# Flamingo block, last stage: mask spread from its turned copy, choices early, gathers moved into the filling tiles

### Which function is being tuned?

```python
x = x + jnp.tanh(g_xattn[0]) * _L0_xattn_ref(_layernorm(x), ctx, ...)
x = x + jnp.tanh(g_ffn[0]) * _L0_ffn_ref(_layernorm(x), ...)       # shared + one routed expert
x = x + jnp.tanh(g_xattn[1]) * _L1_xattn_ref(_layernorm(x), ctx, ...)
x = x + jnp.tanh(g_ffn[1]) * _L1_ffn_ref(_layernorm(x), ...)

def _L1_ffn_ref(hidden_states, router_w, router_b, expert_w, expert_b):
    logits = jnp.einsum('bsh,eh->bse', hidden_states, router_w) + router_b
    routing_weights = jax.nn.softmax(logits, axis=-1)
    _, top_k_indices = jax.lax.top_k(routing_weights, 2)
    mask = jax.nn.one_hot(top_k_indices, 8).sum(axis=-2)
    out = jnp.einsum('bse,ehd,bsd->bsh', mask, expert_w, hidden_states)
    return out + jnp.einsum('bse,eh->bsh', mask, expert_b)
```

### Which lines change?

The spread reads the turned mask: its weights are a 32-row column of an "own row" matrix (1 where the row's number modulo 32 is the expert's), its moving data 32 rows of the turned mask, of alternating row groups (rows 0 to 31, 32 to 63) and alternating PSUM banks. The turn of the mask therefore comes first in TensorE's step, its ScalarE copy first in ScalarE's, and the spread goes behind routing, mixing and both transposes. On VectorE the choice and the mask (`r`) come earlier in the step, between the parts of the statistics, and the second statistics end it. On GpSimd gathers go out at the end of a step, two for each of the first 8 tiles, then three in four steps; four are out ahead instead of three, and the four semaphores of arrival now count whole groups of four tiles.

```diff
--- before.py
+++ after.py
@@ -119,7 +119,7 @@
     LAGS = 6
     REGION = NT * P + P
     SPARE = NS - NT
-    AHEAD = 3
+    AHEAD = 4
 
     with ExitStack() as ctx:
         def sb(name, shape, dt=F32):
@@ -134,10 +134,10 @@
         CV = sb("CV", [P, NT * D])
         VALL = sb("VALL", [P, NT * D])
 
-        CW = [P, P, P, P, E, E, NS, 1, SEQ, TURN * E]
+        CW = [P, P, P, P, E, E, NS, 1, SEQ, TURN * E, 1]
         CO = [sum(CW[:i]) for i in range(len(CW))]
         cst = sb("cst", [P, sum(CW)])
-        identf, upper, ones, decay, exp_no, exp_no8, tile_start, patch_no, place_no, regions = (
+        identf, upper, ones, decay, exp_no, exp_no8, tile_start, patch_no, place_no, regions, row_no = (
             cst[:, o:o + w] for o, w in zip(CO, CW))
         ident16 = sb("ident16", [P, P], F16)
         halfneg = sb("halfneg", [P, 1])
@@ -272,6 +272,7 @@
         picked = sb("picked", [P, 2, 2, E], F16)
         mask1 = sb("mask1", [P, 2, 3 * 32], F16)
         mask1T = sb("mask1T", [3 * 32, 2, P], BF16)
+        own_row = sb("own_row", [P, E], BF16)
         z = vp.rearrange("p s b h c -> p s (b h c)").rearrange("p s (e t) -> p s e t", e=E)
 
         ROWS = E * REGION + SPARE * P
@@ -597,7 +598,7 @@
             def gather(t):
                 pool.indirect_dma_start(out=XN2[:, t, 0:D], out_offset=None, in_=sorted_y,
                                         in_offset=bass.IndirectOffsetOnAxis(ap=places[:, t:t + 1], axis=0))\
-                    .then_inc(y_in[t % 4], 16)
+                    .then_inc(y_in[t // 4 % 4], 16)
 
             pool.wait_ge(places_known, 1)
             for done in stored:
@@ -605,14 +606,16 @@
             for t in range(AHEAD):
                 gather(t)
 
+            def gathered(x):
+
+                return min(AHEAD + 2 * x, AHEAD + 2 * NC + max(x - NC, 0) * 3 // 4, NT)
+
             def last_step(stage):
                 x, v, f, a = (stage(i) for i in (0, 2, 4, 6))
                 if x:
-                    if x.t + AHEAD < NT:
-                        gather(x.t + AHEAD)
                     if x.slot == 0:
                         pool.wait_ge(S["h_added"], Tile(x.quad).done())
-                    pool.wait_ge(y_in[x.slot], 16 * (x.quad + 1))
+                        pool.wait_ge(y_in[x.quad % 4], 64 * (x.quad // 4 + 1))
                     pool.tensor_tensor(X[:, x.cols(D)], X[:, x.cols(D)], XN2[:, x.t, 0:D], ALU.add)\
                         .then_inc(S["l_x2"], 1)
                 if v or a:
@@ -643,6 +646,9 @@
                         pool.wait_ge(S["c_put"], Tile(f.quad).done())
                     pool.tensor_tensor(X[:, f.cols(D)], X[:, f.cols(D)], DP[:, f.cols(D)], ALU.add)\
                         .then_inc(S["l_added"], 1)
+                if x:
+                    for t in range(gathered(x.t), gathered(x.t + 1)):
+                        gather(t)
 
             walk_flat(NT, 12, last_step)
 
@@ -812,6 +818,10 @@
 
             def last_step(stage):
                 l, f, n, b, m = (stage(i) for i in (3, 4, 7, 8, 10))
+                if m:
+                    act.wait_ge(S["l_summed"], m.freed())
+                    act.wait_ge(S["l_mask_turned"], m.done())
+                    nc.scalar.copy(mask1T[:, m.par, :], bank16(0)[0:3 * 32, 512:512 + P]).then_inc(S["l_mask_kept"], 1)
                 if l:
 
                     act.wait_ge(S["l_hnT_done"], l.freed())
@@ -832,10 +842,6 @@
                         act.wait_ge(S["l_masked"], b.freed(back=4))
                     act.wait_ge(S["l_xnT_done"], b.done())
                     nc.scalar.copy(xnT4[:, b.slot, :], PS[:, 2, 0:P]).then_inc(S["l_xnT_kept"], 1)
-                if m:
-                    act.wait_ge(S["l_summed"], m.freed())
-                    act.wait_ge(S["l_mask_turned"], m.done())
-                    nc.scalar.copy(mask1T[:, m.par, :], bank16(0)[0:3 * 32, 512:512 + P]).then_inc(S["l_mask_kept"], 1)
 
             walk(act, NT, 12, last_step, early=filling)
 
@@ -1096,6 +1102,7 @@
 
             def split_router_bias():
 
+                dve.tensor_scalar(own_row[:], exp_no, row_no, None, ALU.is_equal)
                 dve.memset(rbs[:], 0.0).then_inc(bias_ready, 1)
                 dve.tensor_scalar(rb1[:], rb1[:], 1.0 / 32, None, ALU.mult).then_inc(bias_ready, 1)
                 dve.wait_ge(bias_ready, 2)
@@ -1207,60 +1214,59 @@
 
             def last_step(stage):
                 w, a, r, m, o = (stage(i) for i in (1, 6, 9, 10, 12))
+                if r:
+                    both = [P, 2, E]
+                    copies = [P, 3 * 32 // E, E]
+                    dve.wait_ge(S["l_routed"], r.done())
+                    dve.nop(nofuse=True)
+                    dve.max(mx8[:, r.par, :], PS[:, 3, 0:E]).then_inc(S["l_choice"], 1)
                 if w:
                     dve.wait_ge(S["l_x2"], w.done())
                     dve.bn_stats(st[:, w.par, :], X[:, w.cols(D)]).then_inc(S["l_stats"], 1)
+                if r:
+                    dve.wait_ge(S["l_choice"], r.done(4, 0))
+                    dve.nop(nofuse=True)
+                    dve.max_index(ix8[:, r.par, :], mx8[:, r.par, :], PS[:, 3, 0:E]).then_inc(S["l_choice"], 1)
                 if a:
                     dve.wait_ge(S["l_added"], a.done())
                     dve.wait_ge(S["l_mixed"], a.done())
                     dve.tensor_tensor(X[:, a.cols(D)], PS[:, 1, 0:D], X[:, a.cols(D)], ALU.add).then_inc(S["l_x3"], 1)
+                if r:
+                    dve.wait_ge(S["l_choice"], r.done(4, 1))
+                    dve.tensor_tensor(picked[:, r.par], exp_no.unsqueeze(1).to_broadcast(both),
+                                      ix8[:, r.par, 0:2].unsqueeze(2).to_broadcast(both), ALU.is_equal)\
+                        .then_inc(S["l_choice"], 1)
                 if w:
                     dve.wait_ge(S["l_shifts"], w.freed())
                     dve.wait_ge(S["l_stats"], w.done())
                     dve.nop(nofuse=True)
                     dve.bn_aggr(mm[:, w.par, 0, :], st[:, w.par, :]).then_inc(S["l_moments"], 1)
+                if r:
+                    dve.wait_ge(S["l_mask_turned"], r.freed())
+                    dve.wait_ge(S["l_choice"], r.done(4, 2))
+                    dve.tensor_tensor(mask1[:, r.par, :].rearrange("p (c e) -> p c e", e=E),
+                                      picked[:, r.par, 0:1, :].to_broadcast(copies),
+                                      picked[:, r.par, 1:2, :].to_broadcast(copies), ALU.add).then_inc(S["l_choice"], 1)
+                if m:
+
+                    dve.wait_ge(S["l_spread"], m.done())
+                    dve.wait_ge(S["l_summed"], m.freed())
+                    dve.tensor_tensor(z[:, m.par], PS[:, 4:6, :].rearrange("p b (e t) -> p (b e) t", t=P),
+                                      xnT4[:, m.slot, :].unsqueeze(1).to_broadcast([P, E, P]), ALU.mult)\
+                        .then_inc(S["l_masked"], 1)
                 if a:
                     dve.wait_ge(S["l_x3"], a.done())
                     dve.nop(nofuse=True)
                     dve.bn_stats(str_[:, a.par, :], X[:, a.cols(D)]).then_inc(S["l_stats2"], 1)
-                if r:
-                    dve.wait_ge(S["l_routed"], r.done())
-                    dve.nop(nofuse=True)
-                    dve.max(mx8[:, r.par, :], PS[:, 3, 0:E]).then_inc(S["l_choice"], 1)
+                if o:
+                    dve.wait_ge(S["l_summed"], o.done())
+                    dve.tensor_tensor(X[:, o.cols(D)], PS[:, 6 + o.par, 0:D], X[:, o.cols(D)], ALU.add)\
+                        .then_inc(S["l_out_ready"], 1)
                 if a:
                     dve.wait_ge(S["l_shifts"], a.freed() + 4)
                     dve.wait_ge(S["l_stats2"], a.done())
                     dve.nop(nofuse=True)
                     dve.bn_aggr(mm[:, a.par, 1, :], str_[:, a.par, :]).then_inc(S["l_moments2"], 1)
-                if r:
-                    dve.wait_ge(S["l_choice"], r.done(4, 0))
-                    dve.nop(nofuse=True)
-                    dve.max_index(ix8[:, r.par, :], mx8[:, r.par, :], PS[:, 3, 0:E]).then_inc(S["l_choice"], 1)
-                if m:
-
-                    dve.wait_ge(S["l_spread"], m.done())
-                    dve.wait_ge(S["l_summed"], m.freed())
-                    dve.tensor_tensor(z[:, m.par], PS[:, 4:6, :].rearrange("p b (e t) -> p (b e) t", t=P),
-                                      xnT4[:, m.slot, :].unsqueeze(1).to_broadcast([P, E, P]), ALU.mult)\
-                        .then_inc(S["l_masked"], 1)
-                if r:
-                    both = [P, 2, E]
-                    dve.wait_ge(S["l_choice"], r.done(4, 1))
-                    dve.tensor_tensor(picked[:, r.par], exp_no.unsqueeze(1).to_broadcast(both),
-                                      ix8[:, r.par, 0:2].unsqueeze(2).to_broadcast(both), ALU.is_equal)\
-                        .then_inc(S["l_choice"], 1)
-                if o:
-                    dve.wait_ge(S["l_summed"], o.done())
```

(93 more changed lines are left out.)

### Where does the old version spend its time?

The page is one execution under the profiler, slowest core; times in us unless marked ns, Lnnn a source line. Parts: engine busy times, 40 slices in busy tenths (PEclk is TensorE's granted clock), DMA queues, the critical chain, the costliest instruction groups (busy, mean ns, idle before and its releaser), DMA issues. The chain is left out here.

```text
span 500.9 us, 20943 instructions
## 1 busy us (share of the span) xinstructions
PE 446.8 (89%) x6894; PEld 352.1 (70%) x6895; DVE 368.8 (74%) x1175; ACT 286.4 (57%) x803; POOL 298.4 (60%) x742
## 2 busy tenths in 40 slices
PE   1789999999999999986787899988998699999998
PEld 0457777776767677763466787884655599898997
DVE  3567999989898988954469544444766688888984
ACT  2448999998999998874233344434333344344431
POOL 5544775577777777767732222227834898888630
PEclk9999999999999999999899999999999799999999
DMA  7930010000000000000144677761100011111001
GB/s 226 415 131 4 26 26 5 5 10 14 11 12 11 11 12 11 15 22 17 41 154 126 182 212 213 207 195 37 29 10 7 22 34 42 37 37 37 23 23 33
DMA packets 27019, 33.61 MB, mean 67 GB/s; under 512 B 5592, under 2 KB 21776, under 8 KB 26448
## 3 DMA queue, kind: packets, MB, share of 16 engines
q0 software_dynamic: 6272, 17.57, 11.6%
q1 hardware_dynamic: 20112, 15.02, 9.4%
q10 hardware_dynamic: 576, 0.26, 0.2%
HBM read 24.82 MB, written 7.86 MB: 65 GB/s over the span
## 5 line engine op out<-in xcount | busy, mean ns | idle before, releaser
L921 DVE TENSOR_REDUCE negm<-PS 128x4 f16<-128x512 f32 x128 | 81.9, 681 | 1.4 <-PE PS L1290 0.7
L671 ACT ACTIVATE pexp<-PS 128x512 f32<-128x512 f32 x128 | 69.3, 593 | 5.4 <-PE PS L1306 4.8
L1621 PE MATMUL PS<-w,vp 128*128 128x128 f32 x512 | 63.1, 277 | 0.0
L1621 PEld LDWEIGHTS PS<-w,vp 128*128 128x128 f32 x512 | 60.4, 194 | 0.0
L578 POOL DMA_DIRECT2D wst<-in_rt_gate_up_dram x40 | 21.6, 539 | 58.8 <-PE PS L1513 57.8
L1513 PE MATMUL PS<-xsT,wst 128*128 128x128 f32 x320 | 46.0, 287 | 8.0 <-ACT xsT L778 5.1
L1319 PE MATMUL PS<-pexp,vp 128*32 128x64 f32 x2048 | 49.5, 226 | 0.1
L1513 PEld LDWEIGHTS PS<-xsT,wst 128*128 128x128 f32 x320 | 38.7, 191 | 15.2 <-ACT xsT L778 10.5
L1319 PEld LDWEIGHTS PS<-pexp,vp 128*32 128x32 f32 x2048 | 33.7, 111 | 13.6 <-issue 7.5
L774 ACT ACTIVATE oS<-PS 128x256 f32<-128x256 f32 x40 | 15.3, 383 | 46.1 <-PE PS L1513 46.1
L549 POOL DMA_INDIRECT sorted_x<-VALL,posu x32 | 32.9, 1028 | 14.1 <-issue 7.7
(11 more groups left out here) (240 smaller groups left out, 1244.6 us busy)
## 6 DMA issues: line engine op xcount, KB each, us to landing
wst<-in_rt_gate_up_dram POOLq DMA_DIRECT2D x40, 256.0 KB, 3.8
xs<-sorted_x SPq DMA_DIRECT2D x40, 64.0 KB, 3.3
sorted_y<-YS SPq DMA_DIRECT2D x40, 64.0 KB, 2.9
qc<-mT SPq DMA_DIRECT2D x128, 1.0 KB
out_dram<-X SPq DMA_DIRECT2D x32, 64.0 KB
X<-in_x_dram SPq DMA_DIRECT2D x1, 1536.0 KB, 8.9
CK<-in_ctx_k_dram SPq DMA_DIRECT2D x1, 1536.0 KB, 12.1
CV<-in_ctx_v_swapped_dram SPq DMA_DIRECT2D x1, 1536.0 KB, 17.2
```

What stands on the lines that cost most here:

```text
L671: nc.scalar.activation(pexp[:, j, :], PS[:, 2 + j % 2, :], ACT.Exp).then_inc(S["exped"], 1)
L921: dve.tensor_reduce(negm[:, a.par, :, j], PS[:, j % 2, :].rearrange("p (g k) -> p g k", g=G), AX.X, ALU.max, negate=True).then_inc(S["maxe ...
L1621: nc.tensor.matmul(PS[:, 6 + y.par, 0:D], z[:, y.par, e, :], w1[:, e * D:e * D + D], start=(e == 0), stop=False)
```

### How fast was the old version?

| what | value |
|---|---|
| device time | 503.7 us (502.44 to 507.09) |
| profiled execution, span | 500.9 us |
| mean granted TensorE clock | 0.990 |
| TensorE busy | 446.8 us (89%) |
| VectorE busy | 368.8 us (74%) |
| GpSimd busy | 298.4 us (60%) |
| 370 to 380 us: PE, DVE, POOL busy | 9.52, 6.52, 1.23 us of 10 |
| 400 to 430 us: PE, DVE, POOL busy | 29.14, 25.76, 26.80 us of 30 |
| 466 to 481 us: PE, DVE, POOL busy | 14.99, 14.29, 7.73 us of 15 |

### What did the forecast say?

GpSimd was taken to bound the last stage at 3.42 us a step, VectorE close behind, TensorE after the gathers. Savings of 3.8 + 1.6 + 1.3 less 0.6 and 0.5 made 5.6 us, so 498, stated as 497.5 us, range 492 to 503.

### Did it help?

Change in run time: +7.7%.

| | before | after |
|---|---|---|
| device time, median | 506.9 us (502.44 to 519.54, 10 runs) | 544.63 us (539.6 to 546.18, 10 runs) |
| ratio to before | | 1.0768, 95% interval 1.0722 to 1.0814 |
| profiled span, mean granted clock | 500.9 us, 0.990 | 544.3 us, 0.969 |
| last stage, first filling matmul to end | 158.3 us | 193.5 us |
| of it up to the first routing | 46.9 us | 50.3 us |

A forecast was written before the change was run, and what follows sets the result against it.

The forecast's parts named there:

- Earlier choices on VectorE only reorder a full stream.: VectorE in the last stage: choosing earlier in the step changes only the order of a stream without gaps; no cost counted.
- The strongest way to the other side: Late second statistics: a loop of VectorE, GpSimd and next sum, 3.5 us or more, 506 us; slower by over 1%: 0.10.
- GpSimd sets the pace and fewer gathers beside full steps help.: Last stage behind the fillings: three gathers in four steps give 3.18 us a step, saving 3.8 us; steps 25 to 28 save 1.6.
- 0.5 lost where the fillings end: End of the fillings in the last stage: the doubled gathers there may cost 0.5 us.
- The spread would take about 0.2 us instead of 0.41, 1.3 us in all.: TensorE behind the gathers: eight 32-row matmuls hold it about 0.2 us, saving 0.19 us in some seven steps, 1.3 us.
- The new chain of turned mask, copy and spread costs 0.3 us in each of the last two steps.: Last stage: the chain hides behind routing, mixing and transposes until the last two steps, costing about 0.3 us each.

### Why was the prediction wrong?

The forecast was 497.5 us, 492 to 503, faster. Measured were 544.63 us against 506.9, ratio 1.0768. A tile's "mixing" is TensorE's product of it with one 128x128 weight into PSUM bank 1, VectorE's "addition" takes it from there to X, the "sum" is TensorE's eight products with the expert weights, and the "pitch" is the time from one tile's step to the next. Times of the last stage run from its first filling matmul to the end of a profiled execution.

**The main cause** of the slowdown is a loop that the new order closed between TensorE and VectorE over the one PSUM bank of the mixing. VectorE's addition of the mixed tile was moved behind the router's maximum and index; these wait for TensorE's routing, which stands behind the sum of the step before; and the sum stands behind the next mixing, which waits for the addition to free the bank. Its parts add up to 4.42 us a step, against 3.42 us before, and TensorE's mixing waited 32.6 us for the addition. With the addition alone put back in front of the maximum, the kernel took 521.83 us (ratio 1.0315), and with the mixing alone put behind the sum on TensorE and VectorE left as changed, 520.46 us (1.0285). In the other direction, the late addition (with the second statistics drawn behind it) in the kernel before cost 3.2% (522.03 us).

**"Earlier choices on VectorE only reorder a full stream."** This is the step that failed. The term was put at nothing. It was right that the work stays the same (VectorE is busy 372.4 us, 368.8 before), but it priced VectorE by its sum of durations. What counts is what each operation waits for and who waits for it: the maximum and the index take 0.4 us between them, yet moving them ahead of the addition put the engine's wait for TensorE's routing ahead of it too, and the step grew from 3.42 to 4.42 us.

**The strongest way to the other side** was said to be a loop of VectorE's late second statistics, GpSimd and the next sum, 3.5 us a step and 506 us in all. There is such a loop, at 3.68 us a step once the first one is cut, though it closes through VectorE's first moments, which wait for GpSimd's shifts. With addition and second statistics both put back, the kernel took 512.5 us (1.0126), about 2% less than with the addition alone; with only the second statistics put back it stayed at 541.87 us (1.068). So it was the second in rank, hidden behind the first, and the first was not seen.

**GpSimd sets the pace and fewer gathers beside full steps help.** The mechanism was right; the return was in part mis-sized, and the cost was taken for the wrong place: forecast were 5.4 us saved and 0.5 lost where the fillings end. The gathers alone in the kernel before gave ratio 1.0022 (0.9956 to 1.0088); its profile has 4.5 us saved behind the fillings and 3.4 lost in them. While gathers went out the pitch was 3.19 us, for a forecast 3.18; behind the last one it was 3.20 in four steps and not 3.0, which is 0.9 us saved instead of 1.6. The idle stretch of GpSimd did take the gathers in, and the loss came at the first tile. As arrivals are counted by groups of four now, its addition waited 1.70 us for the landing of the fourth gather; VectorE's filling work stands in order behind that tile's statistics, TensorE waited 1.61 us for it, and its next 16 matmuls took 3.63 us instead of 2.05 at a granted clock of 0.55. The rows show this order of events; no run took the counting alone. In the changed kernel the same wait cost 1.6 us without the lower clock (the matmuls took 2.05 us); of its 3.4 us in the fillings 1.2 more came ahead of the last group of such matmuls (45.8 us after the first filling matmul, 42.7 before), and why stays open.

**The spread would take about 0.2 us instead of 0.41, 1.3 us in all.** It took 0.32 us, and 0.16 us were lost ahead of it, so that TensorE's step rose to 3.19 us from 3.01 instead of falling to 2.82. The price was taken from sixteen 32-row matmuls that end in 0.41 us, by halving the count. But those have weights of 64 columns and lie in two row groups and two column halves, four matmuls to each place; the spread's eight have 128 columns in two row groups, four to each place as well. They also run among others of their kind, while the spread stands alone between matmuls of 128 rows. Which of the two made the difference, no run shows.

**The new chain of turned mask, copy and spread costs 0.3 us in each of the last two steps.** That term came out about as forecast: the last two steps, from multiplication to multiplication, took 2.99 and 2.66 us in the changed kernel and 2.68 and 2.42 before, and its chain that ended last names the ScalarE copy ahead of the spread in just these two. But the step ahead of them was longer too, 2.97 us against 2.72.

**The sum** by last stages of the profiles: 35.2 us lost, of which 20.3 go with the addition put back and 8.6 more with the second statistics (173.2 to 164.6). The remaining 6.3 us are gathers, turned mask, spread and the earlier choice; as the gathers alone came out 1.1 us shorter (157.2 against 158.3), some 7 us fall on the mask's new way and the earlier choice. That last share is a difference of profiles, not a run of its own, and its size and cause stay open. Open too is why the changed kernel's profile enters this stage 8.2 us later than the one before (350.8 against 342.6 us), ahead of everything that was changed but a few constants. The profiles of the experiments enter it between 343.5 and 348.2 us, among them at 348.2 the kernel whose earlier stages are those of before, so at least 5.6 us of that can come without any change to them. The granted clock goes with it in part: from 200 us to this stage it averaged 0.99 before and 0.92 in the changed kernel, 0.94 in the one that entered at 348.2 us; but with only the second statistics put back it was 0.92 as well and the stage began at 346.1 us.

### What carries over to other kernels?

Before an operation is moved on an engine that works in order, write down for every engine who waits for whom, and walk round each loop that holds one buffer: its length is the least that a step can take, however little each engine is busy. A slow step can hide a second loop behind the first, so after each cut read the pitch again. And when transfers are moved ahead, look at the first consumer: a semaphore that counts whole groups makes it wait for transfers that it doesn't need.

### What did the runs show of the hardware?

The eight 32-row matmuls in two banks, alone between matmuls of 128 rows, held TensorE 0.32 us; eight matmuls of 128 rows and the same columns held it 0.41 us. Ahead of them no weight load ran for 0.17 us in the changed kernel at 439.45 us, where the ScalarE copy that they read had ended at 437.81 us, and for 0.17 us at 453.27 us with the addition put back. The page "TensorEngine Tiling (Array Packing)" of the Trainium skill states in "Key Properties" that a change of the tiling mode drains the engine; the gap in the traces agrees with that, though no run here separates it from another cause.

After a wait of 1.61 us in the fillings, sixteen matmuls took 3.63 us in the kernel with the gathers alone, at a granted clock of 0.55, close to the lower level of 1.2 GHz; in the kernel before they took 2.05 us. In the changed kernel the same matmuls took 2.05 us at 1.00 behind a wait of 1.60 us (362.75 us), so such a wait doesn't bring the lower clock every time.
